# Loading the two chosen experts of a mixture-of-experts layer: twenty indirect transfers of GpSimd against six plain transfers of SyncE at an address from a register

## The edit

The router writes the two expert numbers as integers (m.pair_e) in place of the row numbers. In e0 the loading moves from POOL to SP: for each u, SP reads a number into a register and issues three plain transfers, those of e2 with an address from the register. The order of all else is kept.

```diff
                 for i, at in enumerate((s.i1, s.i2)):
-                    for c in range(DK):
-                        own.join(dve.tensor_scalar(s.tmp, at, 8.0, float(D), ALU.add, ALU.mult))
-                        own.join(dve.tensor_scalar(s.tmp, s.tmp, m.part_no[:, 0:1], float(c * P), ALU.add, ALU.add))
-                        own.join(dve.tensor_copy(m.w1_rows[:, i, c:c + 1], s.tmp))
-                    for c in range(FH // P):
-                        own.join(dve.tensor_scalar(s.tmp, at, 8.0, float(FH), ALU.add, ALU.mult))
-                        own.join(dve.tensor_scalar(s.tmp, s.tmp, m.part_no[:, 0:1], float(c * P), ALU.add, ALU.add))
-                        own.join(dve.tensor_copy(m.w2_rows[:, i, c:c + 1], s.tmp))
+                    own.join(dve.tensor_scalar(m.pair_e[0:1, i:i + 1], at[0:1, :], 8.0, None, ALU.add))
...
         def load_pair(eng, e2):
             for u in range(2):
-                e = e2 * 2 + u
-                if picked:
-                    for k in range(DK):
-                        eng.indirect_dma_start(w_sb[0][:, u, k, :], None, mats[0], bass.IndirectOffsetOnAxis(
-                            ap=m.w1_rows[:, u, k:k + 1], axis=0)).then_inc(w_in[u], 16)
-                    for k in range(FT[0]):
-                        at = bass.IndirectOffsetOnAxis(ap=m.w2_rows[:, u, k:k + 1], axis=0)
-                        eng.indirect_dma_start(w_sb[1][:, u, k, :], None, mats[1], at).then_inc(w_in[u], 16)
-                        eng.indirect_dma_start(b_sb[0][:, u, 0, k:k + 1], None, biases[0], at).then_inc(w_in[u], 16)
-                    continue
+                e = eng.value_load(m.pair_e[0:1, u:u + 1], min_val=0, max_val=7) if picked else e2 * 2 + u
...
         @block.sync
         def _(sp):
-            if picked:
-                return
...
         @block.gpsimd
         def _(pool):
-            if picked:
-                load_pair(pool, 0)
             low_weights(pool, 0, 0, first_low)
...
-        m.w1_rows, m.w2_rows = sb("w1_rows", [P, 2, DK], I32), sb("w2_rows", [P, 2, FH // P], I32)
+        m.pair_e = sb("pair_e", [1, 2], I32)
...
             lambda: phase_experts(nc, m, "e0", 2, ACT.Gelu, [FH],
-                                  [i["L0_ffn_W1"].rearrange("e d f -> (e d) f"), i["L0_ffn_W2"].rearrange("e f d -> (e f) d")],
-                                  [i["L0_ffn_b1"].rearrange("e (f a) -> (e f) a", a=1)], m.o, picked=True),
+                                  expert_mats(i["L0_ffn_W1"], i["L0_ffn_W2"]), expert_bias(i["L0_ffn_b1"]), m.o, picked=True),
```

More of the change, by code:

```diff
@@ L1644, in phase_experts @@
     h_low = [sem(f"{name}_h{i}_low") for i in range(NH)]
-    if picked:
-        nload = DK + 2 * FT[0]
     with ExitStack() as ctx:
```

## The computation

```python
logits = jnp.mean(x, axis=1) @ Wr + br          # one row of 8 numbers for the whole table
w = softmax(logits); w = softmax(w * scale)     # scale from the expected loads
top_w, top_i = jax.lax.top_k(w, 2); top_w = softmax(top_w)
h = gelu(x @ W1[e] + b1[e])                     # W1: 8 x 256 x 512, for e in top_i
y = h @ W2[e] + b2[e]                           # W2: 8 x 512 x 256
out = _layer_norm(sum over e of top_w[e] * y + x, gamma, beta)
```

## Where the time went without the edit

| what | value |
|---|---|
| median of 3 runs | 2962.51 us (2960.09 to 2966.3) |
| profiled execution, its own time | 2963.95 us |
| its span | 2962.3 us |
| mean granted clock of PE, as a share of full speed | 0.849 |
| PE busy | 2152.7 us (73%) |
| DVE busy | 1733.8 us (59%) |
| ACT busy | 1109.1 us (37%) |
| POOL busy | 565.5 us (19%) |

### Profiler output for the unedited kernel

How to read it: one execution, slowest core, us unless ns; L and a number is a source line. 1 busy time by engine, 2 the same in 40 slices (tenths; PEclk the granted TensorE clock), 3 DMA queues, 4 the chain that set the end, 5 groups by cost and what they waited for, 6 DMA issues and landing times. The chain is left out here.

```text
span 2962.3 us, 45354 instructions
## 1 busy us (share of the span) xinstructions
PE 2152.7 (73%) x12947; PEld 1641.3 (55%) x12948; DVE 1733.8 (59%) x4320; ACT 1109.1 (37%) x2240; POOL 565.5 (19%) x863
## 2 busy tenths in 40 slices
PE   5877886595593782583779349934988887579998
PEld 1233443353393441583349349932877776468887
DVE  7998886425347216666224755554778778345554
ACT  0234776101241101582124127722332232156665
POOL 2322332000302103473100147711000000001100
PEclk9788888697696895797899659966999999589999
DMA  1022343220000311464310035520222121000001
GB/s 43 36 89 106 145 174 160 97 107 1 29 1 4 144 40 45 136 184 132 143 65 1 20 125 168 168 88 19 86 76 86 52 77 36 12 23 11 21 22 35
DMA packets 133359, 222.56 MB, mean 75 GB/s; under 512 B 17565, under 2 KB 98973, under 8 KB 133075
## 3 DMA queue, kind: packets, MB, share of 16 engines
q1 hardware_dynamic: 122119, 190.51, 19.0%
q0 software_dynamic: 11088, 30.03, 3.3%
HBM read 146.27 MB, written 74.24 MB: 74 GB/s over the span
## 5 line engine op out<-in xcount | busy, mean ns | idle before, releaser
L2196 DVE SCALAR_TENSOR_TENSOR att_masked<-dinv_row,att_thr,x_feat 128x512 fp32r<-128x512 f32 x400 | 278.2, 749 | 109.2 <-PE att_ps L2308 94.1
L318 PE MATMUL count_ps<-hot_key,hot_lo 128*128 128x320 f16 x960 | 283.8, 358 | 49.5 <-DVE hot_key L300 28.4
L1917 DVE TENSOR_TENSOR e_h_low<-x_feat,e_h_high 128x512 fp32r<-128x512 f32 (+1 forms) x240 | 169.7, 709 | 245.2 <-ACT e_h_high L1842 245.2
L2308 PE MATMUL att_ps<-att_xl_parts,att_masked 128*128 128x260 f32 x1600 | 266.7, 313 | 59.3 <-DVE att_masked L2196 56.5
L299 DVE TENSOR_SCALAR hot_lo<-o_tok,key_stage 128x128 f16<-128x128 f16 x960 | 261.1, 272 | 49.1 <-POOL key_stage L281 45.3
L300 DVE TENSOR_SCALAR hot_key<-o_tok,key_stage 128x320 f16<-128x320 f16 x960 | 285.5, 297 | 0.2 <-issue 0.2
L797 PE MATMUL g_ps<-g_at,g_y 128*128 128x512 f16 x1170 | 261.4, 386 | 31.9 <-DMA g_at<-counts_t_high 26.3
L2308 PEld LDWEIGHTS att_ps<-att_xl_parts,att_masked 128*128 128x128 f32 x1600 | 222.2, 200 | 102.8 <-DVE att_masked L2196 76.1
L1841 ACT ACTIVATE x_feat<-e_hps,e_b 128x512 f32<-128x512 f32 (+1 forms) x240 | 177.7, 741 | 202.8 <-issue 99.8
L318 PEld LDWEIGHTS count_ps<-hot_key,hot_lo 128*128 128x128 f16 x960 | 98.1, 102 | 223.5 <-DVE hot_key L300 205.8
L797 PEld LDWEIGHTS g_ps<-g_at,g_y 128*128 128x128 f16 x1170 | 115.5, 99 | 175.2 <-DMA g_at<-counts_t_high 27.2
(11 more groups left out here) (471 smaller groups left out, 5211.9 us busy)
## 6 DMA issues: line engine op xcount, KB each, us to landing
g_at<-counts_t_high SPq DMA_DIRECT2D x12, 2560.0 KB
x_feat<-counts_high SPq DMA_DIRECT2D x40, 640.0 KB, 4.2
e_w_in<-in_L_ffn_W SPq DMA_DIRECT2D x35, 512.0 KB, 3.9
e_w_in<-in_L_ffn_expert_w SPq DMA_DIRECT2D x56, 256.0 KB, 3.3
counts_t_high<-turn_high SPq DMA_DIRECT2D x20, 640.0 KB, 3.0
counts_t_low<-turn_low SPq DMA_DIRECT2D x20, 640.0 KB, 4.2
counts_high<-row_high SPq DMA_DIRECT2D x20, 640.0 KB, 3.0
counts_low<-row_low SPq DMA_DIRECT2D x20, 640.0 KB, 4.1
```

The lines of the kernel that those rows point to most:

```text
L318: pe.matmul(acc[:, q % 4, 0:KW], hot_lo[:, j, :], hot_key[:, j, :], start=False, stop=False, skip_group_check=True).then_inc(slot_free, 1)
L1917: dve.tensor_tensor(h_parts[i][1][:, v % 2, f, 0:w], h_sb[i][:, f, 0:w], h_parts[i][0][:, v % 2, f, 0:w].bitcast(F32), ALU.subtract).then_ ...
L2196: dve.scalar_tensor_tensor(S[:, n % RING, :], EL[:, it % 2, u - 1, :], thr[:, t, h:h + 1], A[:, t, :], ALU.is_gt, ALU.mult).then_inc(maske ...
L2308: mm = pe.matmul(ps[:, n % 2 * TB + q, 0:PW], side[:, q * P:(q + 1) * P], moving, start=(t == 0), stop=(t == NT - 1))
```

## Measured

Faster: a run takes 0.71% less time than it did.

| | us |
|---|---|
| before, median | 2961.61 (4 runs, 2960.09 to 2966.3) |
| after, median | 2940.47 (4 runs, 2939.97 to 2944.16) |
| ratio | 0.9929, 95% interval 0.9911 to 0.9946 |
| forecast | 2938.5 (2932 to 2949) |

The account below looks back on a forecast made before the run. No engine is full; e0's start waits for POOL's queue, behind DVE's row-number chain. The terms 7.12 - 0.21 + 7.36 + 10.02 - 0.3 give 24.0 us, so 2962.5 - 24.0 = 2938.5 us, range 2932 to 2949.

Parts of the forecast that it names:

- Row numbers: Router's end: removing DVE's chain of 36 instructions, with two conversions added, starts PE 7.12 us earlier.
- Barrier to transfer: DVE's end to SP's first transfer in e0: 1.67 us including the register load, 0.21 lost.
- Transfer to ACT: First transfer to ACT's start in e0: 6.54 us in place of 13.90, 7.36 gained.
- The 0.2 for the addresses: Between first transfer and ACT's start in e0: working out two more addresses from the register costs 0.2 us.
- the slow bias: Rival for e0's loading: computed address slows the single-element bias; 2951.3 us if on one engine, or slower; chance 0.05.
- ACT to PE: ACT's start to PE's start in e0: 5.72 us in place of 15.74, 10.02 gained.
- shut out: Rival in e0: POOL's low W2 waits for all five of DVE's low x; gain 18.6, 2943.9 us; chance 0.10.
- After PE's start: PE's start to the start of e0's last add: 113.3 us in place of 113.0, 0.3 lost.
- otherwise equal: Phases behind e0: all shifted earlier, with no other change.
- Elsewhere: Outside the changed stretch: POOL's queue empty, SBUF tensors moved by tens of bytes; nothing, between 2 us lost and 2 won.
- if a later phase grows: Sign that the prediction is wrong: a phase behind e0 gets longer; no size given.
- a way to lose all of it: Rival that nothing moves: hidden work comes last or a later phase's granted clock returns the gain; 2962 us, chance 0.03.

Follow-up runs that it names:

- e3: Changed kernel with the 36 DVE instructions of the row numbers put back, result unused; 2952.43 us, ratio 0.9962.
- e5: Changed kernel with experts 0 and 1 as constants in e0's loading, no register load or computed address, output of other experts; one run, 2940.3 us.
- e1: Changed kernel measured and profiled again, no edit; 2942.93 us, ratio 0.9925.
- e4: Kernel before, all twenty indirect transfers kept, but POOL makes the first expert's low W2 ahead of the second expert's ten; 2952.80 us, ratio 0.9961.
- e6: Changed kernel with both low weights of e0's first expert made by DVE, none by POOL; one run, 2942.88 us.
- e7: Changed kernel with e0's biases on their own semaphore, awaited by ACT only ahead of each expert's first Gelu; one run, 2943.47 us.
- e9: Changed kernel with 8 idle DVE steps in the last router, between PE's first products and DVE's softmax; 2945.78 us, ratio 0.9938.
- e10: Changed kernel with 16 idle DVE steps in the last router, between PE's first products and DVE's softmax; one run, 2949.9 us.

## Afterwards

### Why the prediction was right, and where it was off

**The mechanism** up to the end of e0 held at every step that was named. PE waited for POOL's queue, twice; with SP loading, e0 became e2. From the transposes' start to e0's first product the forecast was 33.82 us (771.71 - 737.89) and the profile shows 34.02.

**Row numbers**: forecast 7.12. From the last copy, L1091, to the transposes it was 745.01 - 737.38 = 7.63 and is 735.66 - 735.18 = 0.48, so 7.15; by the router's length 7.3. e3 shows that all of the chain counts.

**Barrier to transfer**: forecast 1.67 after DVE's end, measured 757.07 - 755.42 = 1.65. e5 prices the load at 0.90 there. The two loads took 0.29 and 0.44 us, below the floor of about 600 ns that the Trainium skill gives (DMA: Bandwidth & Descriptors, "Latency and other measured facts"); the trace disagrees with that page here too, by the time of the instruction itself.

**Transfer to ACT**: forecast 6.54, measured 6.91 and, in e1, 7.02; the six profiles of this loading give 6.49 to 7.39. The 0.2 for the addresses fits the 0.15 by which the bias is issued later. The rest of the miss is not shown to be theirs. For the slow bias the prediction took 27 ns a packet from a stretch whose 297 packets moved 0.08 MB. That is some 270 bytes a packet, so larger packets were among them, and 27 ns was not the price of a single element.

**ACT to PE**: forecast 5.72, measured 5.70. e4 shows 10 of the 24 us to be POOL's order alone, and e6 that the meeting of DVE and POOL costs 1.0 us of ACT's start to PE's start. POOL was not shut out. The Trainium skill's rule (SBUF — State Buffer, "SBUF: two separate sides"), that whoever starts first keeps the shared ports for its whole instruction and the other blocks, agrees: POOL's subtraction starts 0.89 us ahead of the first low x and takes 2.44, near its 2.35 alone, and it is DVE's that takes 2.62.

**After PE's start**: forecast 0.3 lost, measured less than 0.1 (113.1 against 113.0). By e7 this stretch moves by up to 1.4 us with the clock, so that the small number is partly luck.

**The sum**, 24.0, was measured as 24.1 at the end of e0. That it is so close is luck in part: 0.4 less from transfer to ACT was made up by 0.3 after PE's start and 0.1 in the router. The step that failed is the one that called all later phases "otherwise equal" and, under "Elsewhere", put them at nothing, with 2 us on either side for moved tensors. The barriers do pass the gain on, up to layer 1's experts: five phases later it is still whole. After that it shrinks, and a sign that the prediction had named for being wrong, "if a later phase grows", came true. In both profiles the last router loses 3.0 us, where the granted clock's high spell is missing, of which 1.0 had been won in the norm ahead; 1 to 2 each are lost in the norm ahead of attention, the experts of layer 2 and the last experts, and 1.4 to 3.3 in layer 1's experts, whose scatter is larger than that. I had named the granted clock as a way to lose all of it and given that no size. Measured at the end by the medians: 21.1 and 20.4 us. Both intervals hold the forecast 24.0 too, so that the 3 us of shortfall are seen twice but are not clear of noise.

**What stays open.** What decides whether the spell comes was not found; e9 and e10 moved the transposes and got it at both places. Layer 1's experts took between 227.3 and 234.9 us over the thirteen profiles, 234.4 and 234.9 in the two of after, but 230.0 in e6; whether that is more than chance is not shown. Nor is it shown how much of the 3 us between 24.1 and the medians is the last router's, for no execution near the median of the changed kernel was profiled. In the norms and the last experts the length goes with the time at the low level over thirteen profiles, but no run sets this time on purpose, and why it falls as it does in one kernel and not in the other stays open.

### What to carry to other kernels

Look in the trace for a stage of the same form that is already loaded the new way: its rows gave every term of this sum to within 0.5 us. Ask of each queue what stands ahead of the work that is waited for: moving one subtraction ahead of ten transfers that nobody needed yet was worth 10 of the 24 us and needs no new kind of transfer. Follow a gain to the end of the program before believing it: of 24 us won early in this one, medians of 21.1 and 20.4 arrived, and single phases far behind the change differed by 1 to 3 us, three of them with the time that PE spent at its low clock. A profiled execution that is the slowest of its runs need not have the later phases of the median one.

### What the runs showed of the hardware

- A register load of one number by SP took 0.29 to 0.44 us, and the first transfer behind it came 0.90 us later than with a constant (e5).
- One bias of 512 single 4-byte numbers behind 1 MB of weights held ACT back by 1.0 us (e7 beside the changed kernel; 0.6 to 1.5 beside its six profiles).
- POOL's indirect transfer took 0.95 us alone and 1.8 to 2.0 beside DVE's low x (e4).
- e0's products began at a granted clock of 0.50 in all thirteen profiles, and the step to 1.00 came 3.0 to 6.0 us after the first of them.
- The same forty products took 14.6 or 17.4 us, with PE's first 3.4 us granted at 2.4 GHz or not, in programs of nearly the same instructions.
